# Adjacency units that end in the next slot's logits, a mask ahead of the branch, and four search rounds in step 0

### Which function is being tuned?

```python
R = S + jnp.eye(N); R = R / R.sum(-1, keepdims=True)
for n in range(2):
    q = Xa @ W1.T @ W2.T;  k = Xa @ W3.T
    probs = softmax(q @ k.T)
    idx = argsort(-probs); sp = take_along_axis(probs, idx); cs = cumsum(sp)
    A = probs * mask(cs - sp < 0.9);  A = A / A.sum(-1, keepdims=True)
    Xf = R @ Xf
    Xa = A @ Xa
    Z = Z + Xf @ U1[n].T + Xa @ U2[n].T
return layernorm(X + Z) * ln_g + ln_b
```

### What was edited?

The last eight chunks of an adjacency unit are issued in the next slot's run of logits, and the other 24 are spread over the 16 units of transposes; VectorE scales the unit after the evacuations of the next slot. The first two units of transposes are issued inside the run of logits. ScalarE's copies are placed differently between its passes. The mask is applied before the flag of open rows is loaded for the branch, and again in each retry, with a threshold of 0 for rows that have none yet; TensorE is told of it after the branch. In step 0 the search has four rounds of eight instead of six.

```diff
...
     FILL = 2
+    TAIL_RX = 8
     STEPS = 2
...
     NWC = N // WC
-    ROUNDS = 6
-    NTOP = 8 * ROUNDS
+    ROUNDS = (4, 6)
+    NTOP = 8 * max(ROUNDS)
     KQ = 10.0
...
             p += 1
-            return [2 * p, 2 * p + 1] if p < FILL else [p + FILL] if p + FILL < PAIRS else []
+            if not 0 <= p < PAIRS - FILL:
+                return []
+            return [2 * p, 2 * p + 1] if p < FILL else [p + FILL]
...
                 if p + 1 < PAIRS:
+                    transposed(2)
                     exp(s, p + 1, 0)
+                    transposed(2)
                     exp(s, p + 1, 1)
...
                     below(s, p + 1, 0, 0)
-                    transposed(1)
+                    transposed(2)
                     act.drain()
...
                     shortfall(s, p + 1, 1).then_inc(f_ready, 1)
-                    transposed(5)
+                    transposed(2)
                     act.drain()
...
-            def window_search(k):
+            def window_search(s, k):
...
                 v_.tensor_reduce(V8, c3[:, :, :, 7], AX.X, ALU.max)
-                for r in range(ROUNDS):
+                for r in range(ROUNDS[s]):
                     for v in range(2):
...
                     dve.drain()
-                    if r < ROUNDS - 1:
+                    if r < ROUNDS[s] - 1:
                         for v in range(2):
...
                         dve.drain()
+                w = 8 * ROUNDS[s]
                 for v in range(2):
-                    c = slice(NTOP * v, NTOP * (v + 1))
-                    v_.tensor_tensor_scan(pre[:, c], ones[:], top[:, c], LH[:, v:v + 1], ALU.mult, ALU.subtract)
+                    c = slice(NTOP * v, NTOP * v + w)
+                    v_.tensor_tensor_scan(pre[:, c], ones[:, 0:w], top[:, c], LH[:, v:v + 1], ALU.mult, ALU.subtract)
                 dve.drain()
                 for v in range(2):
-                    c = slice(NTOP * v, NTOP * (v + 1))
+                    c = slice(NTOP * v, NTOP * v + w)
                     v_.scalar_tensor_tensor(wn[:, c], pre[:, c], d[:, v:v + 1], top[:, c], ALU.is_le, ALU.mult)
...
                 dve.drain()
-                op(v_.tensor_reduce(TC, wn[:].rearrange("p (v c) -> p v c", v=2), AX.X, ALU.max))
+                op(v_.tensor_reduce(TC, wn[:].rearrange("p (v c) -> p v c", v=2)[:, :, 0:w], AX.X, ALU.max))
                 op(v_.tensor_tensor(A2, TC, V8, ALU.is_gt))
...
-            def open_rows(reg, OK_ALL):
+            def open_rows(OK_ALL):
...
                 op(v_.tensor_reduce(flag_i[0:1, 0:1], flag_t[0:1, 0:4], AX.X, ALU.min))
-                dve.load(reg, flag_i[0:1, 0:1])
...
                     window(s, pr, v)
-                window_search(k)
+                window_search(s, k)
                 settle()
...
                 op(v_.tensor_tensor(DONE, DONE, A1, ALU.add))
-                open_rows(reg, DONE)
+                open_rows(DONE)
+                mask(s, pr)
+                dve.load(reg, flag_i[0:1, 0:1])
...
-            def settled(s, pr, reg, between):
-
-                window_search(pr % 3)
-                between()
+            def mask(s, pr):
+
+                for v in range(2):
+                    buf = ring(s, 2 * pr + v)
+                    v_.scalar_tensor_tensor(buf[:], buf[:], TS[:, v:v + 1], buf[:], ALU.is_ge, ALU.mult)
+                dve.drain()
+
+            def settled(s, pr, reg):
+
+                window_search(s, pr % 3)
                 v_.tensor_copy(DONE, OK)
-                v_.tensor_tensor(TS, OK, TC, ALU.mult)
-                open_rows(reg, OK)
+                op(v_.tensor_tensor(TS, OK, TC, ALU.mult))
+                open_rows(OK)
+                mask(s, pr)
+                dve.load(reg, flag_i[0:1, 0:1])
                 with dve.While(lambda: dve.snap(reg) < 1):
                     retry(s, pr, reg)
-
-            def mask(s, pr):
-
-                for v in range(2):
-                    buf = ring(s, 2 * pr + v)
-                    v_.scalar_tensor_tensor(buf[:], buf[:], TS[:, v:v + 1], buf[:], ALU.is_ge, ALU.mult
-                                            ).then_inc(masked, 1)
-                dve.drain()
+                v_.memset(PAR, 0.0).then_inc(masked, 2)
...
                     attended(s, p - 2)
+                if rx_units(p - 1):
+                    scaled(s, rx_units(p - 1)[-1])
                 if len(units) == 2:
                     scaled(s, units[0])
-
-                def between():
-
-                    if units:
-                        scaled(s, units[-1])
-
                 if 0 <= p < PAIRS:
...
                     window(s, p, 1)
-                    settled(s, p, reg, between)
-                    mask(s, p)
-                else:
-                    between()
+                    settled(s, p, reg)
...
+            def chunks(s, p):
+
+                return [(s, r, c) for r in rx_units(p) for c in range(ACH)]
+
             def slot(s, p):
-                rx = [(r, c) for r in rx_units(p) for c in range(ACH)]
+                tail = chunks(s, p - 1)[-TAIL_RX:]
+                own = chunks(s, p)[:-TAIL_RX]
                 behind = p >= 1
-
-                def propagated(n):
-
-                    for r, c in rx[:n]:
-                        propagate(s, r, c)
-                    del rx[:n]
-
                 if p + 1 < PAIRS:
...
                         logits(s, p + 1, i)
+                        if behind and i == 1:
+                            transposes(s, p - 1, 0)
+                            transposes(s, p - 1, 1)
                         if i > 0:
-                            propagated(1)
-                for n in range(16 if behind else 0):
-                    transposes(s, p - 1, n)
-                    propagated(2)
-                    if n > 0:
-                        attend(s, p - 1, n - 1)
+                            for rc in tail[i - 1:i] if i < 2 * NCH - 1 else tail[i - 1:]:
+                                propagate(*rc)
+                else:
+                    for rc in tail:
+                        propagate(*rc)
+                    if behind:
+                        transposes(s, p - 1, 0)
+                        transposes(s, p - 1, 1)
                 if behind:
+                    share = len(own) // 16
+                    extra = len(own) - 16 * share
+                    at = 0
+                    for n in range(16):
+                        if n >= 2:
+                            transposes(s, p - 1, n)
+                        take = share + (1 if n % 2 == 0 and n // 2 < extra else 0)
+                        for rc in own[at:at + take]:
+                            propagate(*rc)
+                        at += take
+                        if n > 0:
+                            attend(s, p - 1, n - 1)
                     attend(s, p - 1, 15)
-                propagated(len(rx))
+                else:
+                    for rc in own:
+                        propagate(*rc)
...
```

More of the change, by code:

```diff
@@ L670, in window_open @@
                 dve.drain()
-            def settled(s, pr, reg, between):
-                window_search(pr % 3)
-                between()
-                v_.tensor_copy(DONE, OK)
-                v_.tensor_tensor(TS, OK, TC, ALU.mult)
-                open_rows(reg, OK)
-                with dve.While(lambda: dve.snap(reg) < 1):
-                    retry(s, pr, reg)
             def mask(s, pr):
@@ L685, in mask @@
                     buf = ring(s, 2 * pr + v)
-                    v_.scalar_tensor_tensor(buf[:], buf[:], TS[:, v:v + 1], buf[:], ALU.is_ge, ALU.mult
-                                            ).then_inc(masked, 1)
+                    v_.scalar_tensor_tensor(buf[:], buf[:], TS[:, v:v + 1], buf[:], ALU.is_ge, ALU.mult)
                 dve.drain()
+            def settled(s, pr, reg):
+                window_search(s, pr % 3)
+                v_.tensor_copy(DONE, OK)
+                op(v_.tensor_tensor(TS, OK, TC, ALU.mult))
+                open_rows(OK)
+                mask(s, pr)
+                dve.load(reg, flag_i[0:1, 0:1])
+                with dve.While(lambda: dve.snap(reg) < 1):
+                    retry(s, pr, reg)
+                v_.memset(PAR, 0.0).then_inc(masked, 2)
             def slot(s, p):
```

### What did one profiled run look like?

One profiled execution on the slowest core, in us unless ns is written; L12 is line 12 of the kernel. 1 busy time (PEld: TensorE's weight loads), 2 busy tenths in 40 slices (PEclk: granted clock), 3 DMA queues, 4 the chain that ended last, 5 costly groups with the idle time before them and its releaser, 6 DMA issues.

```text
span 2690.0 us, 39068 instructions
## 1 busy us (share of the span) xinstructions
PE 1787.0 (66%) x11872; PEld 1549.7 (58%) x11872; DVE 1966.8 (73%) x4994; ACT 1291.7 (48%) x1090; POOL 1133.0 (42%) x2528
## 2 busy tenths in 40 slices
PE   4766777777777732667578577773777777725737
PEld 1556666766666631556446566662776666614736
DVE  5367777777777778787455777777777777787777
ACT  2445555555555521565245455551555555515512
POOL 0253555555555520554015355552455554515502
PEclk9887888888888876888799788986888888968869
DMA  1442222221221200100035122220222222100101
GB/s 44 118 135 62 62 58 63 67 60 59 63 60 56 64 28 20 33 1 1 13 90 167 52 65 66 65 66 18 62 66 66 65 66 66 58 0 1 40 30 32
DMA packets 160128, 148.35 MB, mean 55 GB/s; under 512 B 17280, under 2 KB 157824, under 8 KB 159872
## 3 DMA queue, kind: packets, MB, share of 16 engines
q1 hardware_dynamic: 159872, 145.49, 18.5%
HBM read 141.23 MB, written 4.19 MB: 54 GB/s over the span
## 4 chain that ended last, share of the span: by engine, by line
issue 51%; POOLq 41%; POOL 3%; DVE 3%; PE 1%; DVEq 1%; ACT 0%
POOLq L211 39%; POOL stats L231 2%; POOLq L233 1%; PE pv L873 1%; DVE win L530 0%; POOLq L336 0%; POOL stats L258 0%; POOL stats L257 0%; POOLq L324 0%; DVE cand L533 0%; POOL stats L323 0%; POOL stats L334 0%; PE lg L926 0%; PE aux L862 0%; DVEq L459 0%
## 5 line engine op out<-in xcount | busy, mean ns | idle before, releaser
L389 ACT ACTIVATE junk<-e,stats 128x4096 uint8<-128x4096 f32 x128 | 474.8, 3709 | 244.6 <-POOL stats L231 237.0
L380 ACT ACTIVATE e<-e,stats 128x4096 f32<-128x4096 f32 x64 | 237.4, 3709 | 625.5 <-DVE stats L518 625.5
L873 PE MATMUL pv<-xaE,pt 128*128 128x129 f32 x2048 | 333.9, 316 | 229.8 <-ACT pt L413 225.2
L873 PE MATMUL pv<-hE,pt 128*128 128x129 f32 x2048 | 331.1, 314 | 229.6 <-ACT pt L413 225.2
L413 ACT ACTIVATE pt<-aux 128x512 f32<-128x512 f32 x512 | 290.2, 589 | 387.4 <-PE aux L862 379.6
L873 PEld LDWEIGHTS pv<-xaE,pt 128*128 128x128 f32 x2048 | 302.5, 227 | 249.2 <-ACT pt L413 188.2
L873 PEld LDWEIGHTS pv<-hE,pt 128*128 128x128 f32 x2048 | 300.0, 225 | 248.3 <-ACT pt L413 190.7
L533 DVE MAX8 cand<-win 128x8 f32<-128x256 f32 x1152 | 405.1, 413 | 21.6 <-issue 0.4
L862 PE MATMUL aux<-ident,e 128*128 128x128 f32 x2048 | 352.1, 302 | 59.7 <-DVE e L686 59.7
L530 DVE SCALAR_TENSOR_TENSOR win<-e,sm 128x1024 f32<-128x1024 f32 x288 | 369.9, 1285 | 22.6 <-issue 0.9
L831 PE MATMUL lg<-k_hi,q 128*128 128x512 f16 x512 | 210.1, 410 | 253.6 <-DVE e L511 251.5
(11 more groups left out here) (214 smaller groups left out, 2140.2 us busy)
## 6 DMA issues: line engine op xcount, KB each, us to landing
s_ring<-in_adj_t SPq DMA_DIRECT2D x1024, 128.0 KB, 2.1
xf_rows<-rx_pair SPq DMA_DIRECT2D x16, 128.0 KB, 2.1
e<-xf_rows SPq DMA_DIRECT2D x1, 2048.0 KB, 8.2
out<-e SPq DMA_DIRECT2D x8, 256.0 KB, 2.3
k_hi<-in_u_t SPq DMA_DIRECT2D x4, 64.0 KB, 3.9
win<-in_w_tt SPq DMA_DIRECT2D x2, 64.0 KB, 2.9
ident<-in_ident SPq DMA_DIRECT2D x1, 64.0 KB, 9.5
win<-in_w_t SPq DMA_DIRECT2D x2, 32.0 KB, 2.8
```

The source lines that it names most:

```text
L380: last = a_(buf[:], buf[:], ACT.Exp, bias=m["negm"][:, v:v + 1], scale=LS, accum_out=m["z"][:, v:v + 1])
L389: return a_(junk[:], ring(s, 2 * pr + v)[:], ACT.Sign, bias=m[f"t{n}"][:, v:v + 1], scale=-1.0, accum_out=m[f"g{n}"][:, v:v + 1])
L873: last = mm(pv[:, DE * v:DE * v + D + 1], pt[q % 2][:, P * j:P * (j + 1)], row_tile(srcE[s], t, D + 1), start=t == 0, stop=t == T - 1)
```

### How fast was the old version?

| what | value |
|---|---|
| median time | 2694.26 us |
| the profiled execution: time, span | 2691.85 us, 2690.0 us |
| granted TensorE clock, mean | 0.839 |
| VectorE busy | 1966.8 us (73%) |
| TensorE matmul busy | 1787.0 us (66%) |
| ScalarE busy | 1291.7 us (48%) |
| GpSimd busy | 1133.0 us (42%) |
| TensorE waiting for ScalarE's copies (L413) | 450.4 us |
| VectorE waiting for the adjacency product (L651, L654) | 160.0 + 151.9 us |

### What did the forecast say?

VectorE sets the slot's pace, with TensorE and ScalarE close behind. Slots of 70 and 73 us instead of 69.4 add some 59 us over 28 slots; first and last slots return about 30: likeliest 2725 us, range 2600 to 2790.

### Did it help?

Change in run time: +4.6%.

The changed kernel took 2814.95 us (median of 4 runs, 2814.39 to 2818.14), the kernel before beside it 2692.72 us: a ratio of 1.0457, 95% interval 1.0439 to 1.0475, so 122 us slower. The profiled execution spans 2816.4 us where it was 2690.0 us. The number of passes over a pair is the same as before (1152 of the 256-column MAX8), so four rounds in step 0 brought no retry.

The account below looks back on a forecast made before the run.

Parts of the forecast that it names:

- a late second exp: ScalarE: two copies ahead of the second exp, behind TensorE's wait for VectorE's scaling, chunks and products, delay it about 8 us.
- a mask that holds up GpSimd: The earlier mask pair falls on GpSimd's work for the second threshold: 3 us of delay in step 1, none in step 0.
- the sum of times: One slot as 5.8 + 8 + 47 + 9, about 70 us where it was 69.4; 73 us in step 1.
- the stretch from a slot's last copy to its next exp: Can shrink from 12.7 to about 9 us, as logits no longer wait for the mask.
- a gain in the first and last slots of each step: VectorE alone sets the pace in these slots, so they give back about 30 us.
- VectorE's wait for the adjacency product would go: VectorE's idle time for its unit's last adjacency product, 8.6 us a slot, was expected to go.
- this would hardly shorten the slots: VectorE alone could turn a slot in some 58 or 61 us, but TensorE and ScalarE are close behind.
- the 4 that the spread copies give back: Spreading ScalarE's copies gives back about 4 us of the second exp's delay, leaving 47 us to the last copy.
- The baseline for both steps: A slot before the change lasts 69.4 us from one exp to the next slot's exp.
- The strongest way to the other side: Second exp hardly delayed: slots fall to about 66 us, kernel near 2590 us; chance of any faster outcome 0.34.
- More retries from four rounds: Rows that four rounds of search in step 0 can't settle would add retries; no size given.

### Why was the prediction wrong?

The direction, slower, was right, and the two mechanisms that the prediction named, a late second exp and a mask that holds up GpSimd, are the ones the runs showed. The size was not: 2725 us were forecast, with 2790 us as the upper end, and 2814.95 us were measured. The step that failed is the sum of times: the stretch from a slot's last copy to its next exp, which was to shrink and did not, and a gain in the first and last slots of each step, which turned into a loss.

The main cause of the outcome is the order of ScalarE's instructions: two copies stand between the two exps of a pair, and each waits for a transposed unit that TensorE issues behind a wait for VectorE, three chunks of the adjacency product and a product of the attention. The second exp started 12.9 to 17.1 us after the first instead of 5.8. With those two copies put behind the second exp, and nothing else undone, the kernel took 2720.45 us: 94.5 of the 122 us. The second cause stands in line behind it. The mask, now earlier, falls on GpSimd's small operations that lead to the second threshold. With the copies moved, two of them took 4.19 and 4.25 us in place of 0.20; when the mask was also made to wait for that threshold, the kernel took 2564.56 us, 128 us below the kernel before. That same wait alone, with the exp still late, gave only 2809.69 us: plain slots (those without a retry, away from the ends of the steps) gained 35 us, and the three slots with retries, where VectorE sets the pace, lost 32. Each of the two causes hides the other: moving the copies saved 94.5 us, keeping the mask off saved 5 us, both together 250 us.

- That VectorE's wait for the adjacency product would go (8.6 us a slot): right, 120.9 us of idle time in 14 slots became 23.0. That this would hardly shorten the slots, as TensorE and ScalarE are close behind: right too. VectorE waited 415.1 us for logits instead of 43.0.
- The sum of a slot of step 0 was, in order: 5.8 us from exp to exp, 8 us of delay of the second exp, 47 us from there to the last copy (51 less the 4 that the spread copies give back), and 9 us from the last copy to the next exp, 69.8 us in all. Measured, as the mean of ten plain slots, were 15.9 from exp to exp, 45.6 to the last copy and 11.5 to the next exp: 73.0 us. So the delay was 10.1 us, not 8, and the copies gave back 6, not 4. The last term is the one that was most wrong. It was read as 12.7 us in one slot of the kernel before and put at 9, because the logits would no longer wait for the mask; the mean of the ten slots was 11.5 us before and 11.5 us after. Before, TensorE waited 2.3 to 2.7 us for VectorE behind its first logits in seven of these slots; in the other three, where it waited 0.5 us at most, the stretch did take 9.3 to 9.6 us. After the change the wait is gone, but two other things take its place. TensorE had waited for a copy, its granted clock over the stretch of the traced slot was 0.72 (0.87 in the one before), partly 1.2 and partly 2.4 GHz, and the float16 matmuls of its first two chunks of logits came 0.43 us apart where they are 0.22 us apart later: by estimate 1.4 us. And two units of transposes now stand ahead of the third chunk: 0.9 us. No run separates these.
- That the mask would fall on the second threshold, by about 3 us a slot in step 1 and not in step 0: right in kind and nearly in size. With the mask kept off alone, a plain slot was 2.8 us shorter in step 1 and 0.8 us in step 0.
- The slots were thus forecast at 70 and 73 us and measured at 73.0 and 74.5. The baseline for both steps was the 69.4 us of one slot of step 0; over ten slots it was 69.1 in step 0 and 68.4 in step 1. For the twenty plain slots the forecast comes to 42 us more than before, and 100 us were measured: 45 of the 58 us between them lie in the size of the slots, 13 in the baseline.
- That the first and last slots of the steps would give back about 30 us, since VectorE alone sets the pace there: this step failed outright, and no row was given for it. These slots were to lose 17 us with all others and win 30; they lost 26 us (-0.1 and +4.7 us in the first two slots of the two steps, +12.2 in the last two of step 0, +8.8 in the last of step 1). That is 39 us of what the forecast fell short by; the 58 us of the plain slots are the larger part, and rounding and small differences elsewhere bring the two down to the 90 us in all. In the last slots the second exp is late as in the others (11.9 to 15.5 us); with both causes undone, these end slots together took 8 us less than before, still not 30. In the first two slots of a step the exps are 5.5 to 5.8 us apart, and what cost 4.7 us there was not tried.
- The strongest way to the other side, slots of 66 us if the second exp were hardly delayed, was incomplete: with the exp early the slots took 70.8 and 68.7 us, as the mask then held GpSimd up for its full length in most of them. Only without both did they fall, to 62.8 and 62.2 us.
- More retries from four rounds did not come: 36 passes before and after.

That the mask's instruction keeps GpSimd from working, and not something else at that moment, is shown by the pair of runs that differ in the mask's place alone: held up 4.19 and 4.25 us with it, 0.20 us each without.

### What carries over to other kernels?

In an engine that works in order, an instruction placed ahead of a critical one hands it every wait of its own. Before a copy is put there, ask what its producer must do first, and what that producer waits for; here it ended at the very engine whose wait was to be removed. When work of one engine moves earlier, look at what the others do at its new time, and, if two causes stand in line, undo both in one run: undoing each alone gave 94.5 and 5 us, both 250 us. And a term of a sum is better read as the mean of several slots than from one: here 12.7 us in the one slot was 11.5 us in the mean, and the gain expected from it was not there.

### What did the runs show of the hardware?

A VectorE instruction that reads a tensor twice (the mask, 4.48 us each, two of them) holds GpSimd's instructions of 128x2 elements up until it ends: 4.19 and 4.25 us for operations that take 0.20 us otherwise. The trace before shows it too; what was unexpected is how much a shift of a few microseconds decides. With the copies behind the second exp, slots of one run and step took 70.7 to 71.4 us where both instructions of the mask held up work that leads to the second threshold, and 61.9 us where both came behind it. The Trainium skill, page "SBUF — State Buffer", section "SBUF: two separate sides", says that VectorE and GpSimd share one pair of ports, which is locked for a whole instruction, also when a VectorE instruction has two inputs in SBUF and the GpSimd operation reads SBUF. The traces here agree: 4.19 us before, 4.19 and 4.25 us with the copies moved.

From the mask to VectorE's next instruction, with the load of the flag and the branch between, it took 1.05 to 1.09 us in some slots without a retry and 3.3 to 3.9 us in others, for the same instructions. Both lengths occur in both steps of the changed kernel, so the number of rounds does not decide it; what does was not tried. In the plain slots of the changed kernel VectorE then waits for logits anyway (16.57 us in the slot of the timelines above), so it cost nothing there.
